# Gated cross-attention and expert layer: context product ahead of the hidden layer of the taps, a separate closing product, and three first loads on another queue

### What does this kernel compute?

```python
def _L0_xattn_ref(z, x, pe, ...):              # z = ctx (16,120,256), x = layernorm(x) (16,256,256)
    z = z @ W_in + b_in
    zn = _layernorm(z, g_ln, beta_ln)
    fz = rfft(zn, n=2 * L, axis=1)
    h = silu(pe @ Wp1 + bp1) @ Wp2 + bp2       # pe (512,64), Wp1 (64,320), Wp2 (320,256)
    window = exp(-arange(L) * exp(a[0]))
    wfh = rfft(window[:, None] * h, n=2 * L, axis=0)
    dcwhz = irfft(wfh[None] * fz, n=2 * L, axis=1)[:, :L][:, idx]     # idx: every second step
    xr = _ffn(x, g1, be1, W1a, b1a, W1b, b1b)
    y = xr * dcwhz
    return _ffn(y, g2, be2, W2a, b2a, W2b, b2b)

def _L0_ffn_ref(x, Wm, bm, expert_emb, W1, b1, W2, b2, Wo, bo):       # 16 experts, top 2, 8 heads of 32
    t = (x @ Wm + bm).reshape(-1, 32)
    topw, topi = top_k(softmax(t @ expert_emb), 2)
    eo = gelu(t @ W1[e] + b1[e]) @ W2[e] + b2[e]                      # for each expert e
    return (sum of the chosen eo, weighted).reshape(...) @ Wo + bo

x = x + tanh(g_xattn[0]) * _L0_xattn_ref(ctx_1024, _layernorm(x), ...)
x = x + tanh(g_ffn[0]) * _L0_ffn_ref(_layernorm(x), ...)
```

### What does the change do?

The context product runs ahead of the hidden layer, with 10 warming products instead of 6. HP, CV and RZ are issued by ScalarE's queue; HP is 576 columns instead of 832, since each half of the partitions holds one half of the positions. The hidden layer is six products of 256 columns instead of three of 512, into banks (0,1), (4,5), (6,7), and each silu reads two banks. At the end, VectorE no longer adds the product of step 30 to OS as a whole: the sum with AC[1] is done a step sooner, OS (its first half of tokens) is multiplied by the output weights apart into the same PSUM bank, and the product of step 30 is added to that of step 31 (first half) or to OS (second half).

```diff
--- before.py
+++ after.py
@@ -53,7 +53,7 @@
 ROUTE_B = (8, 8, 9, 9, 10, 10, 11, 11, 12, 12, 14, 14, 14, 15)
 FIN_A = (23, 25)
 B_AT = (1, 2, 7)
-WARM = 6
+WARM = 10
 
 
 KEPT = (0, 1, 2, 3, 4, 5, 16, 17, 18, 19)
@@ -209,6 +209,7 @@
         rm0, rm2, rm, rsum, rinv = (RS[:, 16 * i:16 * i + 16] for i in range(5))
 
 
+        HIDS = ((0, 1), (4, 5), (6, 7))
         ZM, ZR, WM_, WR_ = (0, 2), (4, 5), (6, 7), (2, 3)
         TURN_X = 0
         L2 = (7, 0)
@@ -271,10 +272,7 @@
             return B + b
 
         def sync_program(sp):
-            sp.dma_start(HP[:, :], hp).then_inc(l_hp, 16)
-            sp.dma_start(CV[:, :], cv).then_inc(l_cv, 16)
             sp.dma_start(CW[:, :], cw).then_inc(l_cw, 16)
-            sp.dma_start(RZ, rz).then_inc(l_rz, 16)
             sp.dma_start(WP2[:, :], wp2).then_inc(l_wp2, 16)
             sp.dma_start(X[:, :].rearrange("p (t n) -> p t n", t=4), x.rearrange("(t p) n -> p t n", p=128)).then_inc(l_x, 16)
             sp.dma_start(ID[:, :], idn).then_inc(l_id, 16)
@@ -497,23 +495,21 @@
 
             def finish_last(t):
 
+                if t == 0:
+                    pe.wait_ge(a_gelu, 2 * N)
+                    pe.wait_ge(v_own, len(OWN) - 1)
+                    for g in range(2):
+                        pe.matmul(bank(LAST[t])[:, 0:256], OS[:, 256 * g:256 * g + 128],
+                                  E2[:, 512 + 256 * g:768 + 256 * g], start=(g == 0), stop=False)
                 pe.wait_ge(v_ac, t + 1)
                 for g in range(2):
                     m = pe.matmul(bank(LAST[t])[:, 0:256], product(N - 1)[:, 256 * g + 128 * t:256 * g + 128 * t + 128],
-                                  E2[:, 512 + 256 * g:768 + 256 * g], start=(g == 0), stop=(g == 1))
+                                  E2[:, 512 + 256 * g:768 + 256 * g], start=(g == 0 and t == 1), stop=(g == 1))
                 m.then_inc(p_fin, 1)
 
             pe.wait_ge(v_on, 1)
             warm(WARM, ON, bank(7))
 
-            pe.wait_ge(l_hp, 16)
-            for n in range(3):
-                m_ = 128 if n < 2 else 64
-                own = slice(64 * (n % 2), 64 * (n % 2) + 64)
-                pe.matmul(bank(n)[0:m_, :], HP[own, 512 + 128 * n:512 + 128 * n + m_], HP[own, 0:512],
-                          start=True, stop=True).then_inc(p_hid, 1)
-
-            pe.wait_ge(v_one, 1)
             pe.wait_ge(l_cw, 16)
             for b in range(B):
                 for k in range(2):
@@ -521,6 +517,15 @@
                                   CW[:, 512 + 256 * k:768 + 256 * k], start=(k == 0), stop=(k == 1))
             m.then_inc(p_ctx, 1)
 
+            pe.wait_ge(l_hp, 16)
+            for n in range(3):
+                for h in range(2):
+                    m_ = 128 if n < 2 else 64
+                    own = slice(64 * h, 64 * h + 64)
+                    pe.matmul(bank(HIDS[n][h])[0:m_, 0:256], HP[own, 256 + 128 * n:256 + 128 * n + m_], HP[own, 0:256],
+                              start=True, stop=True).then_inc(p_hid, 1)
+
+            pe.wait_ge(v_one, 1)
             pe.wait_ge(a_hid, 3)
             pe.wait_ge(l_wp2, 16)
             for a in range(2):
@@ -855,14 +860,14 @@
                     room(n)
                 ve.scalar_tensor_tensor(out=product(n), in0=out_bank("down", n), scalar=col(C_B2 + e), in1=w,
                                         op0=ALU.add, op1=ALU.mult).then_inc(v_mul, 1)
-                if n > OWN[0]:
+                if OWN[0] < n < OWN[-1]:
                     ve.wait_ge(v_mul, PLACE[n] + 1)
                     if n > OWN[1]:
-                        ve.wait_ge(v_own, n - OWN[1] + (n == OWN[-1]))
+                        ve.wait_ge(v_own, n - OWN[1] + (n == OWN[-2]))
                     ve.tensor_tensor(OS, OS, product(n), ALU.add).then_inc(v_own, 1)
-                if n == OWN[-2]:
+                if n == OWN[-3]:
                     ve.wait_ge(g_ac, SUMS[N - 1])
-                    ve.wait_ge(v_own, len(OWN) - 2)
+                    ve.wait_ge(v_own, len(OWN) - 3)
                     ve.tensor_tensor(OS, OS, AC[B - 1], ALU.add).then_inc(v_own, 1)
 
             def kept(n):
@@ -883,13 +888,17 @@
 
                 n = N - 1
                 four = lambda y: y.rearrange("p (g n) -> p g n", g=2)[:, :, 128 * t:128 * t + 128]
+                ve.wait_ge(v_own, len(OWN) - 1)
+                if t == 1:
+                    ve.tensor_tensor(four(OS), four(OS), four(product(n - 1)), ALU.add).then_inc(v_own, 1)
                 ve.wait_ge(p_down, n + t + 1)
                 w = spread_row(n)
                 ve.scalar_tensor_tensor(out=four(product(n)), in0=bank(LAST_DOWN[t])[:, 0:256].rearrange("p (g n) -> p g n", g=2),
                                         scalar=col(C_B2 + E - 1), in1=four(w), op0=ALU.add, op1=ALU.mult).then_inc(v_mul, 1)
                 ve.wait_ge(v_mul, n + t + 1)
-                ve.wait_ge(v_own, len(OWN))
-                ve.tensor_tensor(four(product(n)), four(product(n)), four(OS), ALU.add).then_inc(v_ac, 1)
+                if t == 1:
+                    ve.wait_ge(v_own, len(OWN))
+                ve.tensor_tensor(four(product(n)), four(product(n)), four(OS if t else product(n - 1)), ALU.add).then_inc(v_ac, 1)
 
             ve.memset(ON[:, :], 1.0).then_inc(v_on, 1)
             ve.memset(HID[64:65, 1024:1536], 1.0).then_inc(v_one, 1)
@@ -1088,6 +1097,9 @@
                               scale=1.0 / (8 * SC)).then_inc(a_tn, 1)
 
 
+            ac.dma_start(HP[:, 0:576], hp).then_inc(l_hp, 16)
+            ac.dma_start(CV[:, :], cv).then_inc(l_cv, 16)
+            ac.dma_start(RZ, rz).then_inc(l_rz, 16)
             ac.wait_ge(l_cv, 16)
             ac.activation(EA, col(C_A), ACT.Exp).then_inc(a_ea, 1)
             ac.wait_ge(a_ea, 1)
@@ -1095,8 +1107,10 @@
             ac.activation(SM[:, 2:4], CV[:, C_GX:C_GX + 2], ACT.Tanh).then_inc(a_tanh, 1)
             for n in range(3):
                 m = 128 if n < 2 else 64
-                ac.wait_ge(p_hid, n + 1)
-                ac.activation(HID[0:m, 512 * n:512 * n + 512], bank(n)[0:m, :], ACT.Silu,
+                ac.wait_ge(p_hid, 2 * n + 2)
+                by_half = lambda y: y[0:m, :].rearrange("p (h n) -> p h n", h=2)
+                src = by_half(bank(HIDS[n][0], 2))[:, :, 0:256]
+                ac.activation(by_half(HID[:, 512 * n:512 * n + 512]), src, ACT.Silu,
                               bias=CV[0:m, C_BP1 + n:C_BP1 + n + 1]).then_inc(a_hid, 1)
 
 
@@ -1326,7 +1340,7 @@
     ramp = np.broadcast_to(np.tile(np.arange(16, 0, -1, dtype=f32), 16)[None, :], (128, 256))
     fz, fw, fi = transforms()
     shared = [
-        ("hp", np.tile(np.concatenate([a[X + "pe"].T, a[X + "Wp1"]], axis=1), (2, 1))), ("cv", cv), ("x", None),
+        ("hp", np.concatenate([np.concatenate([a[X + "pe"].T[:, 256 * h:256 * h + 256], a[X + "Wp1"]], axis=1) for h in range(2)])), ("cv", cv), ("x", None),
         ("idn", np.eye(128, dtype=f32)), ("cw", None), ("rz", rz), ("rows", rows), ("wp2", by_part(wp2)), ("fz", fz), ("fw", fw),
         ("w1", np.concatenate([by_part(a[X + "W1a"]), by_part(a[X + "W1b"])], axis=1)), ("fi", fi),
         ("w2", np.concatenate([by_part(a[X + "W2a"]), by_part(a[X + "W2b"])], axis=1)),
```

### Where does the old version spend its time?

How to read it: one execution, slowest core, us unless ns; L and a number is a source line. 1 busy time by engine, 2 the same in 40 slices (tenths; PEclk the granted TensorE clock), 3 DMA queues, 4 the chain that set the end, 5 groups by cost and what they waited for, 6 DMA issues and landing times.

```text
span 145.1 us, 2392 instructions; the slowest of 8 cores (142.6 to 145.1 us)
## 1 busy us (share of the span) xinstructions
PE 133.3 (92%) x852; PEld 66.6 (46%) x852; DVE 104.6 (72%) x207; ACT 94.6 (65%) x124; POOL 44.8 (31%) x39
## 2 busy tenths in 40 slices
PE   5779999999999999987999999898999999999942
PEld 2168667458888887662235242121322223322230
DVE  2007996999352727789992999999889569558881
ACT  3720098540002564799997599999999996979600
POOL 0001130001510101001100419346999959890000
PEclk9969999999999999999999999999999999999995
DMA  4799958125500000000001999992029997165002
GB/s 125 190 267 279 309 172 269 42 76 203 175 6 5 0 0 2 0 0 0 0 0 45 221 229 225 237 176 70 0 79 202 229 235 165 38 156 169 5 0 72
DMA packets 6896, 16.96 MB, mean 117 GB/s; under 512 B 1536, under 2 KB 3072, under 8 KB 6784
## 3 DMA queue, kind: packets, MB, share of 16 engines
q1 hardware_dynamic: 6884, 16.81, 44.9%
HBM read 16.01 MB, written 0.79 MB: 116 GB/s over the span
## 4 chain that ended last, share of the span: by engine, by line
PE 57%; DVE 15%; DMA 9%; issue 7%; SPq 5%; ACT 4%; POOL 0%; DVEq 0%; ACTq 0%
PE PS L390 10%; PE PS L374 9%; PE PS L599 5%; PE PS L588 5%; DMA CW<-in_cw 4%; SPq L314 4%; PE PS L530 4%; DMA W<-wtd 3%; PE PS L439 3%; PE PS L611 3%; PE PS L429 3%; PE PS L464 2%; PE PS L520 2%; PE PS L409 2%; PE PS L559 2%
## 5 line engine op out<-in xcount | busy, mean ns | idle before, releaser
L374 PE MATMUL PS<-TS,EW 98*128 98x512 f16 x124 | 33.0, 382 | 2.8 <-DVE TS L753 1.0
L374 PEld LDWEIGHTS PS<-TS,EW 98*128 98x128 f16 x124 | 9.2, 97 | 36.8 <-ACT SPEC L1064 9.6
L1064 ACT ACTIVATE SPEC<-PS 128x1024 f32<-128x1024 f32 x24 | 23.6, 1023 | 3.2 <-PE PS L374 3.0
L1197 POOL TENSOR_TENSOR SM<-SM 128x2 f32<-128x2 f32 (+1 forms) x6 | 5.3, 890 | 44.3 <-DVE SM L686 28.2
L1242 POOL TENSOR_TENSOR W<-W,SPEC 128x512 f32<-128x512 f32 x10 | 14.3, 1427 | 2.8 <-DVE SPEC L873 1.5
L390 PE MATMUL PS<-SPEC,E 128*32 128x512 f32 x88 | 11.7, 605 | 0.0
L1242 POOL TENSOR_TENSOR W<-W,XA 128x512 f32<-128x512 f32 x7 | 9.6, 1378 | 2.7 <-DVE XA L856 2.1
L1064 ACT ACTIVATE EWF<-PS 128x1024 f32<-128x1024 f32 x10 | 10.1, 1040 | 0.3 <-PE PS L374 0.2
L1064 ACT ACTIVATE SP<-PS 128x1024 f32<-128x1024 f32 x10 | 10.0, 1032 | 0.2
L1078 ACT ACTIVATE XT<-PS,CV 128x256 f32<-128x256 f32 x4 | 2.0, 565 | 11.8 <-PE PS L409 11.8
L1242 POOL TENSOR_TENSOR W<-W,XT 128x512 f32<-128x512 f32 x6 | 8.4, 1408 | 3.7 <-DVE XT L856 3.1
(11 more groups left out here) (174 smaller groups left out, 278.3 us busy)
## 6 DMA issues: line engine op xcount, KB each, us to landing
S<-wtd SPq DMA_DIRECT2D x24, 128.0 KB, 4.9
HW<-wtd SPq DMA_DIRECT2D x24, 128.0 KB, 3.9
W<-in_w SPq DMA_DIRECT2D x4, 512.0 KB, 6.9
W<-wtd SPq DMA_DIRECT2D x16, 128.0 KB, 5.2
EWF<-in_ew SPq DMA_DIRECT2D x1, 784.0 KB
E<-in_e SPq DMA_DIRECT2D x1, 640.0 KB, 4.2
CW<-in_cw SPq DMA_DIRECT2D x1, 512.0 KB, 6.3
X<-in_x SPq DMA_DIRECT2D x1, 512.0 KB, 10.9
```

The lines of the kernel that those rows point to most:

```text
L374: m = pe.matmul(pre(k)[:, 512 * q:512 * q + 512], w, TS5[0:98, b, 2 * p + q, :, :].rearrange("p g n -> p (g n)"), start=True, stop=True)
L1064: ac.activation(HB[n % NH][p][:, :], pre(k), ACT.Gelu, scale=1.0 / (SC * SC)).then_inc(a_gelu, 1)
L1197: po.tensor_tensor(x, x, HALF.broadcast_to(list(x.shape)), ALU.pow).then_inc(done, 1)
```

### How fast was the old version?

| what | value |
|---|---|
| median of 3 runs | 148.4 us (147.99 to 148.5) |
| profiled execution's own time | 147.54 us |
| its span, slowest core (core 5) | 145.1 us (8 cores: 142.6 to 145.1) |
| busy PE, DVE, ACT, POOL | 92%, 72%, 65%, 31% |
| chain that ended last | PE 57%, DVE 15%, DMA 9%, issue 7%, SPq 5%, ACT 4% |
| hidden layer on PE (L513) | from 4.13 us, busy 2.33 us |

### What did the forecast say?

Up to 17 us the kernel was taken as bound by loads and TensorE. An earlier start of the taps (1.2 us) plus a shorter end (0.5 us) gave 1.7 us off 148.4 us: 146.7 us, range 145.2 to 148.3 us.

### Did it help?

The kernel now needs 0.76% more time.

| | before | after |
|---|---|---|
| median of 20 runs | 147.82 us | 148.94 us |
| ratio after / before | | 1.0076, 95% interval 1.0048 to 1.0104 |
| span of the profiled execution, slowest core | 145.1 us | 147.6 us (8 cores: 144.3 to 147.6) |

A forecast was written before the change was run, and what follows sets the result against it.

The forecast's parts named there:

- The step that failed: Between hidden layer and taps: the taps wait for their weights WP2, landing at 10 to 10.5 us instead of 11.0 us.
- The steps before it: At the start: CW lands at 5.5 to 7 us; context product near full clock, over by 8 to 9 us, hidden layer behind.
- The 128 KB that HP is shorter: Load of HP ahead of the taps: 128 KB less to bring, some 0.45 us at 272 GB/s.
- The strongest way to the other side: TensorE idles over 1 us before WP2, clock falls, first taps take 449 ns, not 216: about 149.5 us; no chance given.
- The gain at the start: The taps start about 1.2 us sooner and the chain of work after them shifts with them: 1.2 us.
- The term that was too small: At the last products: VectorE loses one whole add before the first half, about 0.3 us in the second; taken as 0.5 us.

### Why was the prediction wrong?

The forecast was 146.7 us (145.2 to 148.3), some 1.2% faster, from taps that start 1.2 us sooner and an end that is 0.5 us shorter; the kernel became 0.76% slower (ratio 1.0076, interval 1.0048 to 1.0104), 148.94 us against 147.82 us.

**The main cause.** CV, 22 KB of biases and constants, was moved to ScalarE's queue and stands there behind HP, the 288 KB of the hidden layer's operands. It was used first at 7.7 to 9.6 us instead of 4.3 to 4.9 us on the eight cores, and ScalarE can't apply silu to the hidden layer without it. TensorE had the hidden layer ready at 9.3 us on the slowest core and then waited 3.19 us; the taps (their second layer, L535) started at 12.45 us instead of 11.54 us, and on five of eight cores they took 7.1 to 8.7 us instead of 5.4 us, as the granted clock had fallen (0.50 on the slowest core). With nothing changed but CV issued ahead of HP, the kernel measured 0.9917 of the kernel before (0.9867 to 0.9967) where the changed kernel on the same chip measured 1.008 (1.0029 to 1.013). That is 1.6%, or 2.4 us, for the place of one small load ahead of a large one.

**The step that failed.** The forecast put the hidden layer right behind the context product and said that the taps would then wait for WP2, their weights, at 10 to 10.5 us. That left out the silus between the hidden layer and the taps, and what they wait for. WP2 was there at 8.4 us (7.5 to 9.5 us on the eight cores); the taps waited for the silus until 12.4 us. The forecast followed CW, HP and WP2 and did not ask when CV would land on the other queue. It took 7.4 us from issue to landing there, where it had taken 3.2 us. And a term was missing even with CV in time: with CV ahead of HP, TensorE stood still for 0.99 us behind the hidden layer on all eight cores, until the silus were done.

**The steps before it held on the slowest core.** CW (context and W_in, for the context product) was expected at 5.5 to 7 us and came at 5.5 us there, on three of the other cores only at 7.1 to 7.6 us. The context product was expected at the full clock and took 1.99 us instead of 3.59 us there. But that gain was there for half of the cores alone: before, four had it at 2.0 us already, and on these TensorE waited 0.6 to 1.8 us for WP2 behind it. After, it took 2.0 us on six of eight. What was gained was lost again in the gap behind the hidden layer. (The 128 KB that HP is shorter are 0.48 us at the 272 GB/s named, not 0.45 us; the sum does not use it.)

**The strongest way to the other side, as it was named,** has the mechanism of a part of the loss: TensorE idles over a microsecond between the hidden layer and the taps, the clock falls, the first taps run at the slow rate. But the forecast tied this to WP2, and the cause was CV. That its 149.5 us is near the 148.94 us measured is luck: 3.7 us lost and 1.2 us won make 150.9 us from 148.4 us, and 150.4 us with the 0.5 us of the end. Measured, the slow taps cost 3.2 us on the slowest core (8.58 us instead of 5.36 us, for some 14 slow records), and they came on five cores of eight. With eight products on ones put into the gap, CV as late as ever, the taps took 5.4 us on all eight cores and the kernel was level with the kernel before (0.9979, 0.9946 to 1.0012), about 1.0% or 1.5 us under the ratio of the changed kernel on other chips. The later start alone, read on one chip between that kernel and the one with CV ahead of HP, is about 0.8% or 1.2 us. So the idle time cost twice: a later start, and a slower clock after it. The Trainium skill, page "TensorE: Matmul & The Clock Gate", section "What's actually happening", tells of two clock levels of which the lower is the default and activity earns the higher; the traces agree, with 0.50 granted after the idle time on the slowest core and 1.00 with the gap filled.

**The gain at the start would have been small anyway.** With CV first, HP lands late in its turn, and the transform of the context starts at 17.2 us in the mean of the cores, against 16.5 us before, and 17.2 us in the profile of another chip where only the end was changed: level at best. The kernel is then 0.8 to 1.0% faster, and the new end alone gave 0.66% (ratio 0.9934, 0.9888 to 0.9981): what is left for the start, 0.2 to 0.4%, is within the intervals. The expected 1.2 us of an earlier start did not appear in any form of the kernel that was run, because what ScalarE's queue carries comes later than it came on the one queue: HP at 7.9 to 9.8 us with CV first, against 3.9 to 4.7 us before.

**The term that was too small.** At the end 0.5 us was forecast, for one add less between the last products. Two adds left that stretch, as the sum with GpSimd's part now runs a step sooner, mostly in idle time of VectorE: from the product of step 29 to that of step 31 it is 2.05 us instead of 3.58 us. From the start of the last gelus to the last write in SBUF it is 8.1 us instead of 9.1 us on six cores, 1.0 us where 0.5 us was forecast, and 1.6 and 1.7 us less on the other two. From the transform of the context to the last write in SBUF the kernel takes 1.2 us less in the mean of the cores. The new end alone, on the kernel before, was worth 1.0 us. The two cores are those on which, before, the closing products after 2.2 us of idle time ran slow (2.6 and 2.7 us instead of 2.0 us); with the own sum multiplied in that time none of the eight cores showed this.

**The sum, as measured.** End about 0.66% to the good, the whole 0.76% to the bad, so the start cost about 1.4%, some 2.1 us, and it is the queue that cost it: with the old order of products and only the three loads moved, the kernel was 2.4% slower (1.0143 to 1.0334, four executions), there with the context product at the lower clock as well, and the hidden layer on five cores. The new order with every load left on the sync engine's queue was not run, so what the order alone is worth stays open.

### What carries over to other kernels?

Before a load is moved to another queue, list for every consumer which of its operands comes last after the move, small ones first: a 22 KB tile of biases can hold up all that a 512 KB tile was sped up for. Try the smallest operand that opens a chain at the head of its queue, ahead of what is large, and then look at what has become late in its place. And where TensorE must wait ahead of a run of products, count the wait twice, since the products behind it may run at half the clock; a few products on ones in the gap take the second part away.

### What did the runs show of the hardware?

Two queues did not share by bytes. What the two queues had moved by 6.0 us in the kernel after (core 5; packets, MB, share of 16 engines; q1 is the sync engine's queue, q10 ScalarE's):

```profile
q1 hardware_dynamic: 256, 0.85, 48.7%
q10 hardware_dynamic: 210, 0.31, 17.8%
```

Nearly as many packets, but 2.7 times the bytes: a packet of these loads is a row of one partition, 4 KB for CW and 176 bytes for CV, and each load has some packets of 4 bytes besides. So loads land in pairs, by their place in the queue and not by their size. On all eight cores of the kernel after, HP (288 KB) took 0.1 to 0.2 us more than CW (512 KB), and CV (22 KB, second in its queue) 0.1 to 0.2 us more than WP2 (384 KB, second in the other). With CV first it was CV that landed with CW (0.1 to 0.2 us behind on seven cores, 0.9 us on one), and HP with WP2 (0.2 to 0.9 us behind). The Trainium skill, page "DMA: Bandwidth & Descriptors", section "Queues, rings and completion order", says that each DMA engine goes round the queues that have work and switches between them by packet; 256 packets against 210 agree with it, if not to the packet. What passes between the last packet of a load and the release of its wait was not looked into.

How long TensorE idled did not by itself say whether the clock fell: among the cores of the changed kernel 2.71 us of idle time left it at the full level and 2.08 us did not.
